# The image's stores ahead of the second third's terms and the block diagonals in the SyncE queue

## The chip, the cores and the metric

The kernel runs on one NeuronCore of a Trainium2 chip. The metric is the device time of one execution in microseconds; lower is better. The time before is the median of three executions, 17914.78 us (17914.12 to 17920.44).

## The reference

64 images of 3 x 224 x 224 go through one block of a vision tower, all in float32. Each image is cut into 14 x 14 patches of 768 numbers, which a matrix turns into 192 features a token; a class token makes it 197 tokens an image, 12608 rows in all. Then follow a linear attention per image and a mixture of 16 experts per row:

```python
h = tok(x)                                     # patches @ W_lin + b_lin, class token in front
h = h + attn(layernorm(h))                     # scores (no softmax) = q k^T / sqrt(192), times v
y = mlp(xn, shared)                            # xn = layernorm(h)
for i in range(16):
    gate_feature = xn * pe[i] @ gate_w + gate_b
    gate_weight, gate_idx = top_k(gate_feature, 96)      # 96 of 192, sorted
    gate_weight = softmax(gate_weight)
    gathered = take_along_axis(xn, gate_idx, axis=-1)
    y = y + mlp(gathered * gate_weight, expert[i])       # silu(a) * b @ down
h = h + silu(layernorm(y) @ m1 + m1_b) @ m2 + m2_b
```

What costs the time is the sorted top 96 of 192 for 16 experts and every row, and the gather by the indices that it gives.

## The kernel before

**Phase A** computes the embedding and the attention of the first four images and leaves three things in DRAM: the rows `h1`, their normed form `x2`, and `x2` split into three bfloat16 parts.

**Phase B** works through the rows in 99 tiles of 128 tokens, one step per tile, steps 0 to 100. Three tiles are in flight: step k sorts tile k, gathers for tile k-1 and finishes tile k-2. In steps 0 to 59 one more image (number k+4) is embedded and attended beside them, so that its rows are in DRAM before the sort needs them. Steps 0 to 2 stand written out, steps 3 to 58 are a loop of two steps a turn, 59 and 60 stand written out, and the rest is a second loop.

A step is written out by hand for each engine, in 48 rounds (`UNITS`) on TensorE, ScalarE and GpSimd and 96 sort rounds on VectorE:

- **VectorE** does nothing but the sort (max8, find index, match replace: L1431, L1434, L1445) and a few small operations. It starts a step with the negated maxima (`nmax`, L1409). Of its waits three matter here: for the exponentials of round 2 (`rtotal`, L1416), for the deviation of the experts' sum (L1420), and for the deviation of the image's rows (`rdev_i`, L1474, two times a step).
- **TensorE, ScalarE and GpSimd** do the gather in the rounds: TensorE broadcasts the placed terms (`broadcast`, L859 and L860), ScalarE makes one-hot marks of them (`mark`, L1117), TensorE multiplies these by block diagonals of the tile's rows (`candidates`, L871), ScalarE copies the result (L1123), GpSimd masks it (L1321), and TensorE sums it (L884). Between these stand the experts' matrices, the gates of the next tile, and the image's seven stages.
- All that is not in the rounds' own banks goes through one PSUM bank, `p_misc`, whose users follow each other in a fixed order: each waits until ScalarE has copied out what the one before it left.
- **SyncE** issues every DMA, in one order.

The image's part: in round 0 TensorE embeds the image (`embed`, L968 and L969, 28 matmuls) and ScalarE copies it out to `h_i` (`keep_rows`, L1146). That copy overwrites what the stores of the image before have read, and so waits for them (`s_io`):

```python
if stage == EMBED:
    wait(act, s_io, 16 * 6 * k)
```

In round 1 the gathered rows of the tile before are transposed into the same bank (`batch`, L902). In rounds 31 to 35 GpSimd norms the rows and splits them in four parts of work, the last at L1355; it counts them in `s_ipart`.

SyncE's order in a step (`body`, L783): the x rows of the next tile; the placed terms of the last third of tile k-1 (cast by ScalarE in round 2); the shared and residual rows; the terms of the first third (cast in round 24); the output rows (L806, after the last MLP in round 34); the next image's patches (L757, needs the bank's `attend` in round 24); the terms of the second third (`place_terms(k, 1)`, L780 and L781, cast in round 42); two halves of the block diagonals of tile k (`load_diagonal`, L751, 24 DMAs each; the first needs the candidates of round 40, the second those of round 48); and the image's six stores (`store_image`, L766 to L768). TensorE waits for the first half of the diagonals before the first candidates of the next step (L867), which follow the embedding in its order, and for the second before the ninth.

Of the kernel before, what the change touches and what calls it, by code (L numbers as in the profile page):

```python
# [92 lines left out]
def with_image(k):  # L93

    return 0 <= k < INSIDE if isinstance(k, int) else looping["images"]
# [24 lines left out]
def wait(engine, semaphore, value):  # L120

    if isinstance(value, int) and value <= 0:
        return
    engine.wait_ge(semaphore, value)
# [314 lines left out]
def phase_b(nc, t, h1_dram, x2_dram, parts_dram, out):  # L439

    with ExitStack() as ctx:
# [164 lines left out]
        def steps(engine, body):  # L606


            for k in range(3):
                body(k, k % 2)  # L610
            looping["images"] = True
            with engine.Fori(3, INSIDE - 2, 2) as k:
                body(k, 1)
                body(k + 1, 0)
            body(INSIDE - 1, (INSIDE - 1) % 2)
            body(INSIDE, INSIDE % 2)
            looping["images"] = False
            with engine.Fori(INSIDE + 1, TILES - 1, 2) as k:
                body(k, 1)
                body(k + 1, 0)  # L620
            body(TILES, TILES % 2)
            body(TILES + 1, (TILES + 1) % 2)
# [3 lines left out]
        with ExitStack():  # L626
# [6 lines left out]
            with nc.Block() as block:  # L633
                @block.sync
                def _(sp):
                    for dst, src in loads:
                        sp.dma_start(dst, src).then_inc(s_w, 16)
                    sp.dma_start(pos_w, t["pos_w"]).then_inc(s_pe, 16)
                    sp.dma_start(posT[0:HALF, :], t["posT"]).then_inc(s_pe, 16)
                    sp.dma_start(pos_b, t["pos_b"]).then_inc(s_pe, 16)  # L640
                    sp.dma_start(raw_w, t["gate_w"]).then_inc(s_pe, 16)
                    for e in range(E):
                        sp.dma_start(gatew[HALF:HALF + 1, 1, e * D:(e + 1) * D], t["gate_b"]).then_inc(s_pe, 16)
                    sp.wait_ge(s_w, N_W)
# [55 lines left out]
        def sorts(k):  # L700
            return not isinstance(k, int) or k < TILES

        def gathers(k):
            return not isinstance(k, int) or 1 <= k <= TILES

        def finishes(k):
            return not isinstance(k, int) or k >= 2
# [29 lines left out]
        with nc.Block() as block:  # L737
            @block.sync
            def _(sp):
                sp.dma_start(xin[:], x2_dram[0:128]).then_inc(s_xin, 16)  # L740

                def load_diagonal(k, half):

                    span = slice(GROUPS // 2 * half, GROUPS // 2 * (half + 1))
                    wait(sp, s_cp, UNITS * k - GROUPS // 2 * (1 - half))
                    sp.sem_inc(s_held_sp, 1)
                    for m in range(SPLIT):
                        rows = parts_dram[m, bass.ds(128 * k, 128)].rearrange(
                            "(g t) (h l) -> t h g l", t=GROUP, l=LO)
                        for b in range(GROUP):  # L750
                            sp.dma_start(xbd[b * LO:b * LO + HI, m, span, b, :], rows[b][:, span]).then_inc(s_bd[half], 16)  # L751

                def load_patches(k):

                    wait(sp, s_ip, STAGES * k)
                    sp.sem_inc(s_held_sp, 1)
                    sp.dma_start(patches[:], t["patches"][bass.ds(LEAD + k, 1)]  # L757
                                 .rearrange("a p c n -> (a p) (c n)")).then_inc(s_ii, 16)

                def store_image(k):  # L760

                    sp.wait_ge(s_ipart, 4 * (k + 1))
                    sp.sem_inc(s_held_sp, 1)
                    for c, size in enumerate(CHUNK):
                        rows = bass.ds(TOKENS * (k + LEAD) + c * CHUNK[0], size)
                        sp.dma_start(h1_dram[rows], h_i[0:size, c, :]).then_inc(s_io, 16)  # L766
                        sp.dma_start(x2_dram[rows], x_i[0:size, c, :]).then_inc(s_io, 16)
                        sp.dma_start(parts_dram[:, rows].rearrange("m p n -> p m n"),  # L768
                                     parts[0:size, :, c, :]).then_inc(s_io, 16)

                def place_terms(k, c):

                    n = PARTS * k + c
                    sp.wait_ge(s_cast, 2 * (n + 1))
                    sp.sem_inc(s_held_sp, 1)
                    wait(sp, s_bp, UNITS * (k - 1) + GROUPS * (c + 1))
                    sp.sem_inc(s_held_sp, 1)
                    for half in range(2):
                        tokens = slice(64 * half, 64 * half + 64)
                        sp.dma_start(terms[c][0:64, half], digits[tokens]).then_inc(s_q, 16)  # L780
                        sp.dma_start(terms[c][64:128, half], squares[tokens]).then_inc(s_q, 16)  # L781

                def body(k, parity):  # L783
                    if sorts(k):

                        wait(sp, s_io, 16 * 6 * (k - 1 if with_image(k - 1) or with_image(k) else INSIDE))
                        sp.sem_inc(s_held_sp, 1)
                        sp.wait_ge(s_xtp, k + 1)
                        sp.sem_inc(s_held_sp, 1)
                        sp.dma_start(xin[:], x2_dram[bass.ds(128 * (k + 1), 128)]).then_inc(s_xin, 16)  # L790
                    if gathers(k):
                        place_terms(k - 1, PARTS - 1)
                    if gathers(k):
                        wait(sp, s_xsp, k - 1)
                        sp.sem_inc(s_held_sp, 1)
                        sp.dma_start(xsh[:], x2_dram[bass.ds(128 * (k - 1), 128)]).then_inc(s_xsh, 16)
                    if finishes(k):
                        wait(sp, s_o, k - 2)
                        sp.sem_inc(s_held_sp, 1)
                        sp.dma_start(h1t[:], h1_dram[bass.ds(128 * (k - 2), 128)]).then_inc(s_h1, 16)  # L800
                    if sorts(k):
                        place_terms(k, 0)
                    if finishes(k):
                        sp.wait_ge(s_o, k - 1)
                        sp.sem_inc(s_held_sp, 1)
                        sp.dma_start(out[bass.ds(128 * (k - 2), 128)], res[:]).then_inc(s_out, 16)  # L806
                    if with_image(k) and not (isinstance(k, int) and k == INSIDE - 1):
                        load_patches(k + 1)
                    if sorts(k):
                        place_terms(k, 1)  # L810
                        load_diagonal(k, 0)
                        load_diagonal(k, 1)
                    if with_image(k):
                        store_image(k)
                load_patches(0)
                steps(sp, body)
                sp.wait_ge(s_out, 16 * TILES)

# [738 lines left out]
```

## Time and profile before

| | before |
|---|---|
| median of three executions | 17914.78 us |
| the profiled execution | 17910.74 us |
| its span, first to last instruction | 17908.9 us |
| VectorE busy | 16973.5 us, 95% |
| TensorE busy (matmul) | 15319.5 us, 86% |
| ScalarE busy | 11956.7 us, 67% |
| GpSimd busy | 9435.0 us, 53% |
| mean granted TensorE clock | 0.937 |
| chain that ended last | VectorE 39%, TensorE 35%, ScalarE 9%, issue 7%, SyncE queue 5% |

Shares are averages over the whole span: the first 60 steps, with an image, and the rest, without one, are not alike, and the rows below look into both. In the rows PE is TensorE, DVE is VectorE, ACT is ScalarE, POOL is GpSimd and SPq is SyncE's queue; L and a number is a line of the kernel. The granted clock is a share of 2.4 GHz.

### The profile page before, as it was taken

The page shows a single profiled execution, that of the slowest core. Times are in us where ns is not written, and L with a number is a line of the kernel's source. Part 1 is how long each engine was busy: PE and PEld are TensorE (multiplying, and loading weights), DVE is VectorE, ACT ScalarE, POOL GpSimd, SP SyncE. Part 2 cuts the span into 40 slices and gives each one's busy share as a digit, 9 for nine tenths or more (in the row PEclk, how much of TensorE's full clock was granted, in tenths as well). Part 3 has the DMA queues.
Part 4 walks back from the last instruction along what each step waited for, and adds up shares of the span by engine and source line. Part 5 has one row for each costly group of instructions (what it writes and reads, how often), then busy time and mean ns, then how long its engine had stood idle before and what let it go on. Part 6 is the DMA issues. An engine that isn't in the chain of part 4 may idle for free.

```text
span 17908.9 us, 331871 instructions
## 1 busy us (share of the span) xinstructions
PE 15319.5 (86%) x67520; PEld 9060.1 (51%) x67520; DVE 16973.5 (95%) x92624; ACT 11956.7 (67%) x21916; POOL 9435.0 (53%) x9194
## 2 busy tenths in 40 slices
PE   4888888888888888888888888888888888888888
PEld 2555555555555555555555555445444454444445
DVE  6999999999999999999999999999999999999996
ACT  2666676666666666666666666666666666666666
POOL 1555555555555555555555555555555555555555
PEclk6999999999999999999999999999999999999999
DMA  1000000000000010101000000000000000000000
GB/s 41 21 18 20 19 20 19 20 20 19 21 19 21 17 22 17 22 17 22 17 21 18 20 19 17 14 14 12 14 14 14 15 12 14 14 14 14 12 14 11
DMA packets 750830, 317.62 MB, mean 18 GB/s; under 512 B 583923, under 2 KB 663635, under 8 KB 748179
## 3 DMA queue, kind: packets, MB, share of 16 engines
q1 hardware_dynamic: 748371, 291.80, 7.9%
q8 instruction: 693, 11.35, 0.3%
q14 instruction: 1766, 14.47, 0.3%
HBM read 91.59 MB, written 44.14 MB: 8 GB/s over the span
## 4 chain that ended last, share of the span: by engine, by line
DVE 39%; PE 35%; ACT 9%; issue 7%; SPq 5%; POOL 3%; DMA 1%; ACTq 0%; POOLq 0%; DVEq 0%; another core or an unknown queue 0%
DVE idx L1434 14%; DVE g L1445 13%; DVE w L1431 11%; PE acc L884 10%; PE p_cand L871 7%; SPq L751 4%; PE p_h L920 4%; PE p_misc L848 3%; PE p_y L932 3%; PE pair L859 3%; PE pair L860 2%; ACT w L1213 2%; ACT marks L1117 2%; ACT cand L1123 1%; POOL squares L1291 1%
## 5 line engine op out<-in xcount | busy, mean ns | idle before, releaser
L1321 POOL TENSOR_TENSOR cand<-marks,cand 128x512 f32<-128x512 bf16 x4752 | 5511.4, 1162 | 6254.9 <-ACT cand L1123 6249.0
L1434 DVE FIND_INDEX8 idx<-w,g 128x8 uint16<-128x192 f32 x19008 | 6458.1, 352 | 0.0
L1117 ACT ACTIVATE marks<-pair,slot_bias 128x1024 bf16<-128x1024 f32 x4752 | 5278.7, 1111 | 1269.9 <-PE pair L860 1254.3
L1445 DVE MATCH_REPLACE8 g<-w,g 128x192 f32<-128x192 f32 x17424 | 5839.8, 343 | 0.0
L1431 DVE MAX8 w<-g 128x8 f32<-128x192 f32 x19008 | 5791.7, 346 | 0.0
L884 PE MATMUL acc<-cand,gather 128*128 128x512 f32 x9504 | 4942.1, 604 | 591.5 <-ACT gat L1129 305.8
L871 PE MATMUL p_cand<-marks,xbd 128*128 128x512 bf16 x14256 | 4005.6, 391 | 0.0
L1123 ACT ACTIVATE cand<-p_cand 128x512 f32<-128x512 f32 x4752 | 2817.7, 593 | 17.3 <-PE p_cand L871 17.3
L884 PEld LDWEIGHTS acc<-cand,gather 128*128 128x128 f32 x9504 | 1800.0, 193 | 1459.5 <-POOL cand L1321 439.0
L859 PE MATMUL pair<-terms,pick 128*128 128x512 bf16 x4752 | 1887.4, 397 | 607.4 <-ACT marks L1117 497.9
L871 PEld LDWEIGHTS p_cand<-marks,xbd 128*128 128x128 bf16 x14256 | 1427.1, 100 | 1802.2 <-issue 231.7
L920 PEld LDWEIGHTS p_h<-gwt,w_gu 96*96 96x96 f32 x12672 | 1556.3, 163 | 799.7 <-issue 796.4
L848 PE MATMUL p_misc<-gatew,xt 96*128 96x384 f32 (+1 forms) x3196 | 1326.2, 541 | 716.1 <-ACT gwt L1137 658.1
L860 PE MATMUL pair<-terms,pick 128*128 128x512 bf16 x4752 | 1872.9, 394 | 72.5 <-issue 72.5
L920 PE MATMUL p_h<-gwt,w_gu 96*96 96x128 f32 x12672 | 1645.8, 272 | 1.3 <-ACT act L1221 0.7
L932 PEld LDWEIGHTS p_y<-w_dn,act 96*128 96x128 f32 x6336 | 1132.0, 192 | 770.6 <-issue 744.7
L1316 POOL TENSOR_TENSOR act<-act 96x256 f32<-96x256 f32 x1782 | 1289.8, 724 | 367.7 <-ACT act L1221 367.1
L1220 ACT ACTIVATE act<-p_h 96x256 f32<-96x256 f32 x1782 | 677.6, 380 | 1174.0 <-PE p_h L920 1011.7
L1434 DVE MATCH_VALUE_LOAD idx<-w,g 128x8 f32 x19008 | 1385.3, 73 | 0.0
L1445 DVE MATCH_VALUE_LOAD g<-w,g 128x8 f32 x17424 | 1340.0, 77 | 0.0
L932 PE MATMUL p_y<-w_dn,act 96*128 96x192 f32 x6336 | 1303.2, 327 | 0.9 <-POOL act L1316 0.9
L848 PEld LDWEIGHTS p_misc<-gatew,xt 96*128 96x128 f32 (+1 forms) x3196 | 637.7, 209 | 1049.7 <-ACT gwt L1137 679.0
(154 smaller groups left out, 12537.5 us busy)
## 6 DMA issues: line engine op xcount, KB each, us to landing
terms<-digits SPq DMA_DIRECT2D x594, 128.0 KB, 2.3
terms<-squares SPq DMA_DIRECT2D x594, 128.0 KB, 2.3
xbd<-parts_scratch SPq DMA_DIRECT2D x4752, 3.0 KB
patches_b<-in_patches SPq DMA_DIRECT2D x60, 591.0 KB, 3.8
xin<-x_scratch SPq DMA_DIRECT2D x100, 96.0 KB, 2.0
xsh<-x_scratch SPq DMA_DIRECT2D x99, 96.0 KB, 2.1
h1t<-h_scratch SPq DMA_DIRECT2D x99, 96.0 KB, 2.0
out_rows<-res SPq DMA_DIRECT2D x99, 96.0 KB, 1.7
```

Of the source, the lines that this page charges most:

```text
L848: mm = nc.tensor.matmul(p_misc[:, 0:2 * D], xt[0:HALF + f, f, :], gatew[0:HALF + f, f, 2 * q * D:2 * (q + 1) * D], start=f == 0, stop=f == 1)
L859: nc.tensor.matmul(pair[:, 0, :], pick[:, grp, :], terms[c][:, half, 0, :], start=True, stop=True)
L871: mm = nc.tensor.matmul(p_cand[:, u % 2, :], xbd[:, m, u % GROUPS].rearrange("p a b -> p (a b)"), marks[u % RING][:, 0, :], start=m == 0, ...
L884: nc.tensor.matmul(acc[:, :], gather[:, first:first + 128], cand[u % DEEP][:], start=grp == 0, stop=grp == GROUPS - 1).then_inc(s_acc, 1)
L920: mm = nc.tensor.matmul(p_h[0:HALF, m * 128:(m + 1) * 128], w_gu[:, e, m * HALF:(m + 1) * HALF], gwt[(e // BATCH) % 2][:, e % BATCH, :], s ...
L932: mm = nc.tensor.matmul(p_y[:, 0:D], act_s[b % 2][:, 0, f * 128:(f + 1) * 128], wd, start=b == 0 and f == 0, stop=b == BLOCKS - 1 and f == 1)
L1117: nc.scalar.activation(marks[u % RING][:], pair[:], ACT.Relu, bias=slot_bias[:], scale=-1.0).then_inc(s_hot, 1)
L1123: nc.scalar.activation(cand[u % DEEP][:], p_cand[:, u % 2, :], ACT.Copy).then_inc(s_cs, 1)
L1321: nc.gpsimd.tensor_tensor(cand[u % DEEP][:], marks[u % RING][:, 1, :], cand[u % DEEP][:], ALU.mult).then_inc(s_kept, 1)
L1431: nc.vector.max(tops[i], feats[i]).then_inc(s_sort, 1)
L1434: op = nc.vector.max_index(idx[:, 2 * pair + i, 8 * r:8 * r + 8], tops[i], feats[i])
L1445: nc.vector.match_replace(feats[i], tops[i], feats[i], LOWEST).then_inc(s_sort, 1)
```

## The change

The image's six stores, with their wait for GpSimd's split, move in SyncE's order from the end of the step to the place right behind the next image's patches, ahead of the second third's terms and both halves of the block diagonals. No other engine's program changes.

```diff
                     if with_image(k) and not (isinstance(k, int) and k == INSIDE - 1):
                         load_patches(k + 1)
+                    if with_image(k):
+                        store_image(k)
                     if sorts(k):
                         place_terms(k, 1)
                         load_diagonal(k, 0)
                         load_diagonal(k, 1)
-                    if with_image(k):
-                        store_image(k)
```

## Rows read from the trace of the kernel before

**Rows 1.** Timeline of DVE: start us, us, instruction, [idle before]; the steps' first instruction.

```profile
5943.81 0.33 DVE L1409 TENSOR_SCALAR nmax<-w 128x16 f32<-128x16 f32 x1
...
6304.98 0.33 DVE L1409 TENSOR_SCALAR nmax<-w 128x16 f32<-128x16 f32 x1
...
12734.17 0.17 DVE L1409 TENSOR_SCALAR nmax<-w 128x16 f32<-128x16 f32 x1
...
13079.00 0.17 DVE L1409 TENSOR_SCALAR nmax<-w 128x16 f32<-128x16 f32 x1
```

**Rows 2.** Waits of DVE in step 32: total us, times, longest us.

```profile
DVE rstd_b L1420 <- ACT sd_b L1252: 4.2, 1, 4.2
DVE rtotal L1416 <- ACT w L1213: 2.1, 1, 2.1
DVE rdev_i L1474 <- ACT dev_i L1161: 1.6, 1, 1.6
```

**Rows 3.** Waits of ACT over the whole span.

```profile
ACT h_i L1146 <- DMA parts_scratch<-parts_b: 546.6, 56, 11.7
...
ACT h_i L1146 <- PE p_misc L969: 23.0, 3, 8.1
```

**Rows 4.** Waits of PE over the whole span.

```profile
PE p_misc L902 <- ACT h_i L1146: 262.5, 55, 7.5
```

**Rows 5.** Timeline of SyncE's queue, end of step 32 and start of 33.

```profile
6086.25 0.33 SPq L757 DMA_DIRECT2D patches_b<-in_patches  x1
6107.25 0.49 SPq L780 DMA_DIRECT2D terms<-digits  x1
...
6110.01 26.52 SPq L751 DMA_DIRECT2D xbd<-parts_scratch  x48
...
6139.26 0.33 SPq L768 DMA_DIRECT2D parts_scratch<-parts_b  x1
```

**Rows 6.** Timelines of ACT and PE, start of step 33 (odd).

```profile
6141.49 0.33 ACT L1146 ACTIVATE h_i<-p_misc 99x192 f32<-99x192 f32 x1 [7.52 <-DMA parts_scratch<-parts_b]
...
6132.16 0.59 PE L860 MATMUL pair<-terms,pick 128*128 128x512 bf16 x1 [2.88 <-issue]
...
6138.47 0.56 PE L969 MATMUL p_misc<-row_base,row_kind 2*98 2x192 f32 x2
...
6142.27 1.09 PE L902 MATMUL p_misc<-ident_b,w 128*96 128x128 f32 x4 [2.06 <-ACT h_i L1146]
```

**Rows 7.** Timeline of POOL, the last part of the split in step 32.

```profile
6084.13 1.05 POOL L1355 TENSOR_TENSOR parts_b<-qt_rest,parts_b 99x192 bf16<-99x192 f32 x2
```

**Rows 8.** Timelines of ACT and PE, start of step 32 (even).

```profile
5959.71 0.33 ACT L1146 ACTIVATE h_i<-p_misc 99x192 f32<-99x192 f32 x1 [10.89 <-DMA parts_scratch<-parts_b]
...
5962.65 1.11 ACT L1117 ACTIVATE marks<-pair,slot_bias 128x1024 bf16<-128x1024 f32 x1 [0.25 <-PE pair L860]
...
5952.08 0.56 PE L969 MATMUL p_misc<-row_base,row_kind 2*98 2x192 f32 x2
...
5960.50 1.09 PE L902 MATMUL p_misc<-ident_b,w 128*96 128x128 f32 x4 [6.67 <-ACT h_i L1146]
```

**Rows 9.** Timelines of ACT and PE, start of step 31 (odd).

```profile
5780.68 0.33 ACT L1146 ACTIVATE h_i<-p_misc 99x192 f32<-99x192 f32 x1 [8.12 <-PE p_misc L969]
...
5783.26 1.11 ACT L1117 ACTIVATE marks<-pair,slot_bias 128x1024 bf16<-128x1024 f32 x1
...
5780.07 0.57 PE L969 MATMUL p_misc<-row_base,row_kind 2*98 2x192 f32 x2
```

**Rows 10.** Windows: stretch, busy us of each engine (instructions), PEclk, DMA share, GB/s.

```profile
5959.60:5962.60 3.00, 2.10 (x7) 1.07 (x8) 3.00 (x18) 2.70 (x7) 0.75 (x2) 0.50 0.11 31
5780.70:5783.70 3.00, 2.79 (x16) 1.43 (x15) 3.00 (x17) 3.00 (x8) 0.88 (x2) 1.00 0.14 36
```

**Rows 11.** Timelines of DVE and POOL in step 32: a reciprocal and its use.

```profile
5982.39 0.15 DVE L1474 RECIPROCAL rdev_i<-dev_i 99x2 f32<-99x2 f32 x1
...
5988.11 0.99 POOL L1334 TENSOR_SCALAR x_i<-h_i,nmu_i,rdev_i 99x192 f32<-99x192 f32 x2
```

## The prediction, made before the changed kernel was run

> **What bounds the kernel now.** I read the page first, then the waits engine by engine, then single steps in the timeline. On the page VectorE is busy for 95% of the span and TensorE for 86%, which looks like a kernel bound by VectorE's sort. The waits say otherwise for the first 60 steps, the ones with an image. VectorE starts a step at 5943.81 and the next but one at 6304.98: 361.17 us for two steps, 180.6 each. Of the steps without an image, two take from 12734.17 to 13079.00: 344.83 us, 172.4 each [rows 1]. So a step with an image is 8.2 us longer than what VectorE alone needs (give or take its two small reciprocals), and VectorE spends that time waiting: in step 32 it waits 2.1 us for the exponentials, 4.2 us for the experts' deviation and 1.6 us for the image's, 7.9 us together, each time for ScalarE [rows 2]. In these steps the ring of TensorE, ScalarE and GpSimd through the 48 rounds sets the pace, and VectorE follows.
>
> That ring has one large hole. ScalarE's first image instruction, the copy of the embedding (L1146), waits in 56 steps for the image before it to be stored, 546.6 us in all [rows 3]. TensorE stands still with it: 262.5 us, in 55 steps, before the transposes of L902, which want the same PSUM bank [rows 4].
>
> The SyncE queue shows why the stores are late. Its order is: terms of the second third (from 6107.25), 48 issues for the two halves of the block diagonals (6110.01, for 26.52 us, so until 6136.5), and only then the six stores, the last at 6139.26 [rows 5]. ScalarE starts at 6141.49, 2.2 us after that issue [rows 6]. The data had been there for 51 us: GpSimd's last split (L1355) began at 6084.13 and lasted 1.05 us [rows 7].
>
> **The change, part by part.** Nothing is added or dropped; six DMA issues and one semaphore wait per step with an image move ahead of four terms issues and 48 diagonal issues.
>
> *Where the stores land now.* SyncE has issued the next image's patches at 6086.25 and has nothing to issue until 6107.25, 20.7 us later [rows 5]. The split is over at 6085.2 [rows 7], so the wait for it is met when the queue comes to it. Six issues at the spacing of the diagonals' (26.52 / 48 = 0.55 us) take 3.3 us: done by about 6090, landed 2.2 us later, 15 us before anything else is due in the queue. The terms and the diagonals keep their times, because they wait for ScalarE's cast at round 42 and not for the queue. The next step's x load, which stood behind the stores, comes up to 3.3 us earlier; nobody waits for it. The moved cost is nothing as long as that 20.7 us hole covers it; without it the terms would come 3.3 us later, and the diagonals with them. The first half of the diagonals is issued by 6110.01 + 13.3 = 6123.3, and TensorE uses it behind the embedding, which ends at 6139.03 [rows 5, 6], so even then 15.7 - 3.3 = 12 us remain, less the landing.
>
> *What the removed wait is worth.* Not its 546.6 us, since below it lies TensorE's embedding, for which ScalarE would wait anyhow. Step 32: the embedding ends at 5952.08 + 0.56 = 5952.64, ScalarE starts at 5959.71, so 7.07 us go [rows 8]. Step 33: 6138.47 + 0.56 = 6139.03 against 6141.49, 2.46 us [rows 6]. The odd step gains less because its loop jump makes TensorE late, while the SyncE path is no longer. What is late next is the embedding itself, and some steps already show that end: in step 31 ScalarE started 0.04 us after the embedding (5780.07 + 0.57 against 5780.68) [rows 9], one of three waits put down to L969 [rows 3]. Nothing else stood in the way there.
>
> *Sum over the steps.* TensorE's own idle time before L902 was 6.67 us in step 32 and 2.06 us in step 33, in both 0.40 us less than what goes [rows 6, 8]. Over all steps: 262.5 + 55 x 0.40 = 284.5 us [rows 4].
>
> *A second term, the clock.* Between the copy and the second mark after it (the third of its step) lie 5962.65 - 5959.71 = 2.94 us in step 32, but 5783.26 - 5780.68 = 2.58 us in step 31 [rows 8, 9], 0.36 us less. The granted clock tells the two apart: 0.50 in the 3 us from 5959.6, after TensorE had idled for 6.67 us, and 1.00 from 5780.7, where it had not [rows 10]; that is 1.2 against 2.4 GHz. Without the hole TensorE does not idle there. I take 0.36 us for the 28 even steps (10 us) and for about half of the odd ones, whose hole is short (5 us): 15 us. Its bounds are 0 and 55 x 0.36 = 20 us. The Trainium skill, "TensorE: Matmul & The Clock Gate", Part 1, says that the throttled clock is the default and that activity releases it; the rows agree in direction. A sum that takes no notice of this rule is 284.5 us, one with it 299.5.
>
> *Does VectorE let it through?* In an even step the ring comes 7.07 + 0.36 = 7.43 us earlier against VectorE's start. VectorE can come earlier by its own waits, 2.1 + 4.2 + 1.6 = 7.9 us [rows 2]. So 0.5 us of waiting is left at its last wait, and the ring still sets the pace. Inside the step there is one place where the ring in turn needs VectorE: GpSimd norms the image's rows (L1334) at 5988.11 with the reciprocal that VectorE finished at 5982.39 + 0.15, 5.57 us before [rows 11]. GpSimd comes 7.43 us earlier, VectorE only by the 2.1 us of its first wait: 5.57 - 5.33 = 0.24 us remain. Tight, but it holds; if it gave way by some tenths, an even step would lose these tenths. In the odd steps the gain is far below both margins.
>
> Total 284.5 + 15 = 299.5 us. The profiled execution took 17910.74 us (span 17908.9), so 17611.2; the median of the runs shown, 17914.78, is 4.0 us above it, and I forecast **17615 us** for the median, 1.7% less.
>
> **Rivals.**
> (a) *The odd steps give nothing.* Every odd step but the first begins with a loop jump, and TensorE then idles for want of instructions (2.88 us before L860 in step 33) [rows 6]; ScalarE may have such a hole too, hidden under the copy's wait, and it would come to light now. Then only the even steps count: 28, and steps 3 and 59, which have no jump before them and are taken like even ones: 30 x 7.43 = 223 us, and the time is 17692. For it: odd steps are where the holes differ. Against: step 31 is odd, and ScalarE ran there without a hole from the embedding on [rows 9].
> (b) *VectorE takes over early.* If its real margin in even steps is smaller than I read, say 2 us less because its own work stretches or because L1334 holds the ring, 28 x 2 = 56 us are lost: 17671. The floor from the other side is VectorE alone: 57 x 8.2 = 467 us of gain, 17447, but the ring cannot reach it, since the embedding stays ahead of the copy.
> (c) *Nothing changes.* The copy waits for something else that ends at the same time: 17915. Against: in step 31, with a late embedding, the copy starts at once [rows 9], and in step 33 it starts 2.2 us after the last store's issue [rows 5, 6].
> (d) *Slower.* SyncE is held at the stores' wait because GpSimd's split ends late, and terms and diagonals queue behind it. It decides from the point where the split ends over 21 us later than now plus the 14 us or so that the diagonals have; a split 45 us late would cost 10 us a step, 570 us, less the 300 gained: 18185. The Trainium skill, "DMA: Bandwidth & Descriptors", Anatomy of one DMA, speaks for this form: a DMA's semaphore wait is served on the issuing sequencer before dispatch, so what stands behind it waits too. Against it: the split ends before the queue gets there [rows 5, 7], and both are timed by the same rounds.
>
> **How the numbers follow.** The forecast has 0.80, (a) 0.07, (b) 0.08, (c) 0.03, (d) 0.02. Own range of the forecast: 0 to 20 us for the clock term, and some 15 us to both sides for the odd steps, whose holes differ (0.04 us in step 31, 2.46 in step 33). The range asked for reaches down to 17580 (all of the clock term, and more hidden in the odd steps) and up to 17680, which takes in (b): 17580 to 17680. A run is told from no change beyond 0.2%, 36 us. Forecast, (a) and (b) are all faster by more: 0.95; within 0.2%: 0.03; slower: 0.02.
>
> **What would show it.** In the profile after: the six stores issued right behind the patches, about 50 us before the step's end. The row of L1146 waiting for the stores gone, and a row of L1146 waiting for L969 in its place, near 60 times and about 546.6 + 23.0 - 284.5 = 285 us. L902's wait for L1146 gone. Two steps with an image at about 361.2 - 10.2 = 351 us; the steps without an image unchanged at 344.8. VectorE's three waits down from 7.9 to under 1 us in even steps. The granted clock near 1.00 after the copy. The prediction is wrong if L1146 waits for a DMA still, if ScalarE shows new idle time for want of instructions or on VectorE, or if the diagonals (L871 of rounds 1 and 9) are waited for.

## The result, and the profile after

The changed kernel takes 17604.35 us (median of four runs, 17603.38 to 17606.91) against 17914.45 us for the kernel before (17912.99 to 17920.44): 310 us less, a ratio of 0.9826 with the 95% interval [0.9809, 0.9844]. I had forecast 17615.

The engines do the same work, and only SyncE in another order. On the page of the changed kernel (engine, busy us, share of the span, instructions) TensorE's busy time fell by 108 us though it issues the same instructions, while its mean granted clock rose from 0.937 to 0.942; VectorE's, ScalarE's and GpSimd's moved by 14 us at most:

```profile
span 17601.6 us, 331871 instructions
...
PE 15211.6 (86%) x67520; PEld 9016.6 (51%) x67520; DVE 16966.7 (96%) x92624; ACT 11951.7 (68%) x21916; POOL 9448.9 (54%) x9194
...
DVE 40%; PE 40%; ACT 9%; issue 6%; POOL 4%; ACTq 0%; POOLq 0%; DVEq 0%; DMA 0%; another core or an unknown queue 0%
```

The last line is the chain of work that ended last, by engine: SyncE's queue held 5% of it before and does not appear now.

ScalarE's waits in the changed kernel have no row for the stores any more; against [rows 3] the copy at the start of a step waits for the embedding alone:

```profile
ACT h_i L1146 <- PE p_misc L969: 278.9, 58, 9.5
```

The SyncE queue in step 32 answers to [rows 5]. The stores follow the patches at once; terms and diagonals come at the same distance from each other as before:

```profile
5923.18 0.34 SPq L757 DMA_DIRECT2D patches_b<-in_patches  x1
5923.86 0.36 SPq L766 DMA_DIRECT2D h_scratch<-h_i  x1
...
5926.31 0.33 SPq L768 DMA_DIRECT2D parts_scratch<-parts_b  x1
5944.20 0.50 SPq L780 DMA_DIRECT2D terms<-digits  x1
...
5946.96 26.21 SPq L751 DMA_DIRECT2D xbd<-parts_scratch  x48
```

Step 32 of the changed kernel, ScalarE and TensorE in the timeline, answers to [rows 8]:

```profile
5796.99 0.33 ACT L1146 ACTIVATE h_i<-p_misc 99x192 f32<-99x192 f32 x1 [3.86 <-PE p_misc L969]
...
5799.58 1.11 ACT L1117 ACTIVATE marks<-pair,slot_bias 128x1024 bf16<-128x1024 f32 x1
...
5796.39 0.56 PE L969 MATMUL p_misc<-row_base,row_kind 2*98 2x192 f32 x2
...
5797.98 0.60 PE L902 MATMUL p_misc<-ident_b,w 128*96 128x128 f32 x4
```

The copy starts 0.04 us after the embedding's end (5796.95), where it was 7.07 before, and TensorE does not idle before L902. The second mark follows the copy by 2.59 us instead of 2.94. The granted clock (the figure before the last two) in the 3 us around the copy, once in an even and once in an odd step, is the full one, where it was 0.50 in the step of [rows 10] with the long hole:

```profile
5796.60:5799.60 3.00, 2.79 (x15) 1.32 (x15) 3.00 (x18) 2.61 (x8) 2.04 (x4) 1.00 0.12 7
5976.40:5979.40 3.00, 2.79 (x16) 1.43 (x15) 3.00 (x19) 3.00 (x8) 0.88 (x2) 1.00 0.12 33
```

Of VectorE's three waits in step 32, 7.9 us in [rows 2], this is all that is left:

```profile
DVE rdev_i L1474 <- ACT dev_i L1161: 0.7, 1, 0.7
```

The starts of VectorE's steps in its timeline answer to [rows 1]. Steps 32 and 33 take 6139.57 - 5788.12 = 351.45 us together, 361.17 before, and two without an image 344.60, 344.83 before:

```profile
5788.12 0.33 DVE L1409 TENSOR_SCALAR nmax<-w 128x16 f32<-128x16 f32 x1
...
6139.57 0.33 DVE L1409 TENSOR_SCALAR nmax<-w 128x16 f32<-128x16 f32 x1
...
12423.44 0.17 DVE L1409 TENSOR_SCALAR nmax<-w 128x16 f32<-128x16 f32 x1
...
12768.04 0.17 DVE L1409 TENSOR_SCALAR nmax<-w 128x16 f32<-128x16 f32 x1
```

**The ledger.** From the starts of L1409 in both traces I took every step's length. The 28 even steps of the loop (4 to 58) went from 182.03 to 174.32 us on average, the 27 odd ones (5 to 57) from 180.12 to 177.01, step 3 from 174.57 to 171.26 and step 59 from 179.95 to 172.16. That is 28 x 7.71 + 27 x 3.11 + 3.3 + 7.8 = 311 us. Steps 1 and 2 and those after 59 did not change; the very last, where nothing is sorted, gave 3.2 us back.

### The profile page after: what moved, and what is told of

The parts are those of the page before. It is cut to its first block, busy times and chain, and to the rows that moved or that the text cites. A ratio compares the mean times of both kernels' runs of the same rounds, so it can differ in the third digit from the quotient of the medians.

```text
span 17601.6 us, 331871 instructions
## 1 busy us (share of the span) xinstructions
PE 15211.6 (86%) x67520; PEld 9016.6 (51%) x67520; DVE 16966.7 (96%) x92624; ACT 11951.7 (68%) x21916; POOL 9448.9 (54%) x9194
## 4 chain that ended last, share of the span: by engine, by line
DVE 40%; PE 40%; ACT 9%; issue 6%; POOL 4%; ACTq 0%; POOLq 0%; DVEq 0%; DMA 0%; another core or an unknown queue 0%
DVE idx L1434 15%; DVE g L1445 14%; DVE w L1431 12%; PE acc L884 11%; PE p_cand L871 7%; PE p_h L920 4%; PE p_y L932 3%; PE p_misc L848 3%; PE pair L859 3%; PE pair L860 3%; ACT w L1213 2%; ACT marks L1117 2%; PE p_misc L968 2%; POOL squares L1291 1%; POOL squares L1294 1%
## 5 line engine op out<-in xcount | busy, mean ns | idle before, releaser
L859 PE MATMUL pair<-terms,pick 128*128 128x512 bf16 x4752 | 1865.7, 393 | 624.9 <-ACT marks L1117 517.7
L860 PE MATMUL pair<-terms,pick 128*128 128x512 bf16 x4752 | 1852.6, 390 | 70.7 <-issue 70.7
```

What stands on the lines that cost most here:

```text
L859: nc.tensor.matmul(pair[:, 0, :], pick[:, grp, :], terms[c][:, half, 0, :], start=True, stop=True)
```

## The experiments

Each was timed beside the kernel before on its own chip; the median of before was 17909.24, 17915.77 and 17908.13 us in the three groups (e1 to e4, e5 to u4, u8 and u4b).

**Which neighbour matters.** The stores behind the terms and ahead of the diagonals:

```diff
                     if sorts(k):
                         place_terms(k, 1)
+                    if with_image(k):
+                        store_image(k)
+                    if sorts(k):
                         load_diagonal(k, 0)
                         load_diagonal(k, 1)
-                    if with_image(k):
-                        store_image(k)
```

> The stores stand behind the second third's terms and ahead of both halves of the diagonals. Theory (ScalarE's copy waits for the stores, and what holds these is the 26.5 us of diagonal issues): in step 32 of the kernel before the terms are issued by 6109.7, so the stores land by about 6115, 24 us before the embedding ends; the diagonals come 3.3 us later and have 15 us of room. Time as after the change, 17604, within 10 us. Rival (the stores must be in the idle hole of the queue, or the diagonals' delay costs something): the 3.3 us of each step show, up to 57 x 3.3 = 188 us, 17790.

Measured: 17602.66 us, ratio 0.9830 [0.9815, 0.9845], the same as the change. Passing the terms is worth nothing; the 26 us of diagonal issues are all of it. The diagonals' delay of some 3 us cost nothing either.

**The two kinds of steps apart.** The stores early in odd steps alone, so that the wait at the start of even steps goes (e2), and the other way round (e3):

```diff
-                    if with_image(k):
+                    if with_image(k) and parity == 1:        # e3: parity == 0
                         store_image(k)
                     if sorts(k):
...
+                    if with_image(k) and not (parity == 1):
+                        store_image(k)
```

> The stores are early in odd steps alone, so the waits at the start of even steps go. Theory (each step gives its own hole, one after the other): 28 even steps at 7.39 + 0.36 us, less a little where VectorE is late: 28 x 7.7 = 216 us less than before, 17699. Rival (the steps are coupled, so a hole that is closed comes back as a wait on VectorE or the other hole): under 150 us less, over 17765.

> The stores are early in even steps alone, so the waits at the start of odd steps go. Theory: 28 odd steps at 2.5 us of hole, 0.2 of clock after it and 0.4 of a shorter embedding (its mean fell from 7.47 to 7.09 us), 3.1 us each and some us at both ends of the series: 90 to 100 us less than before, 17820. Rival (the shorter embedding of the odd steps comes from the even steps' hole, whose idle time throttles TensorE): 80 us less or under, 17835. With e2 the two must add up to the change's 310 us if the holes are independent.

Measured: e2 17693.23 us, ratio 0.9881 [0.9866, 0.9896], 216.0 us less; e3 17810.64 us, ratio 0.9948 [0.9933, 0.9963], 98.6 us less. The sum, 314.6, is the change's 310 within the spread of the chip's runs (e3's four lie between 17806 and 17825). The holes are independent. Not all of e3's 98.6 us come from steps with a loop jump: steps 3 and 59, which are odd and have none, gave 3.3 and 7.8 us. The rows of the copy's waits in both kernels (first e2, then e3; us in total, times, longest) show what is left in each:

```profile
ACT h_i L1148 <- DMA parts_scratch<-parts_b: 215.1, 25, 11.7
ACT h_i L1148 <- PE p_misc L971: 150.1, 33, 10.0
```

```profile
ACT h_i L1148 <- DMA parts_scratch<-parts_b: 315.2, 29, 11.6
ACT h_i L1148 <- PE p_misc L971: 167.7, 30, 8.1
```

The shorter embedding of the odd steps (mean 7.09 us after, 7.47 before) is 7.04 in e3 and 7.62 in e2. These means hide two kinds of steps. In the kernel before, 7 of the 27 odd steps with a jump have an embedding of 9.2 to 9.5 us and the other 20 have 6.81 in the mean; in the changed kernel none is over 7.5. In e2 there are 6 long ones and in e3 there are 4, although e3's odd steps have their stores early. What differs is TensorE's clock. Here are its rows at the start of step 33 of the changed kernel, then windows over its first and second half of the embedding, then one over the whole long embedding of step 31 in the kernel before:

```profile
5965.77 0.39 PE L859 MATMUL pair<-terms,pick 128*128 128x512 bf16 x1 [2.21 <-issue]
5968.77 0.58 PE L860 MATMUL pair<-terms,pick 128*128 128x512 bf16 x1 [2.61 <-issue]
5969.14 4.04 PE L968 MATMUL p_misc<-wlin_b,patches_b 128*99 128x192 f32 x12
...
5973.65 2.19 PE L968 MATMUL p_misc<-wlin_b,patches_b 128*98 128x192 f32 x12
```

```profile
5969.20:5972.20 3.00, 3.00 (x11) 2.69 (x11) 3.00 (x18) 1.11 (x1) 2.86 (x2) 0.50 0.13 12
5973.30:5976.30 3.00, 3.00 (x17) 2.25 (x18) 3.00 (x17) 0.00 (x0) 0.00 (x0) 1.00 0.05 5
```

```profile
5771.20:5780.60 9.40, 9.40 (x30) 7.03 (x29) 9.40 (x53) 1.11 (x1) 2.90 (x2) 0.53 0.27 62
```

Behind the two idle times of the jump (2.21 us before L859, 2.61 before L860) twelve matmuls take 4.04 us at a granted clock of 0.50, and the next twelve, of the same form but for one column of weights, 2.19 us at 1.00. In step 31 of before the clock stays near 0.50 for nearly the whole embedding, which takes 9.53 us. In even steps all 28 take 5.22 us. So the odd embedding is as long as the clock stays low in it; why it stayed low to the end in 7 steps of one kernel and in none of the other is not shown.

**The clock alone.** The kernel before, with TensorE kept busy in the even steps' hole; the results of the added matmuls are not used (`FILL` is 24):

```diff
+                            if r == 1 and parity == 0 and with_image(k) and gathers(k):
+                                wait(pe, s_cs, UNITS * (k - 1))
+                                for _ in range(FILL):
+                                    nc.tensor.matmul(p_cand[:, 1, :], xbd[:, 0, 0].rearrange("p a b -> p (a b)"),
+                                                     marks[0][:, 0, :], start=True, stop=True)
                             if r in BATCH_ROUNDS[2:]:
                                 batch(k, BATCH_ROUNDS.index(r), parity)
```

> The kernel before with 24 added matmuls of 512 columns in even steps, in TensorE's idle time ahead of L902 (5 of its 6.7 us), into a bank that is free; their results are not used. All holes stay. Theory (the idle time throttles TensorE, and its work behind the hole runs at 1.2 GHz): the second mark comes 2.58 us after the copy instead of 2.94, granted clock near 1.00 there, 28 x 0.36 = 10 us less than before, 17904. Rival (the 0.36 us come from something else that the hole brings, such as the order of the DMA landing and the copy): no change, 17914.

Measured: 17895.10 us, 14.1 less, but the ratio 0.9993 [0.9984, 1.0002] does not tell it from no change, and the total mixes several things, as the steps' lengths show below. The even steps of the trace answer the question. TensorE and ScalarE in step 32 of this kernel, then its granted clock:

```profile
5949.32 5.34 PE L1067 MATMUL p_cand<-marks,xbd 128*128 128x512 bf16 x24
5956.72 0.64 PE L903 MATMUL p_misc<-ident_b,w 128*96 128x128 f32 x4 [2.06 <-ACT h_i L1152]
...
5955.93 0.33 ACT L1152 ACTIVATE h_i<-p_misc 99x192 f32<-99x192 f32 x1 [11.46 <-DMA parts_scratch<-parts_b]
...
5958.51 1.12 ACT L1123 ACTIVATE marks<-pair,slot_bias 128x1024 bf16<-128x1024 f32 x1
```

```profile
5956.00:5959.00 3.00, 1.91 (x9) 0.88 (x10) 3.00 (x18) 3.00 (x8) 0.93 (x2) 0.87 0.07 23
```

The hole is still there (7.36 us in the mean of the even steps, 7.39 before), and the second mark comes 2.58 us after the copy in this step, 2.63 in the mean: the clock, 0.87 here against 0.50 in [rows 10], carries most or all of the 0.36 us. The even steps' mean length fell from 182.03 to 181.66, 28 x 0.37 = 10 us. The odd steps changed too, with no matmul added in them: they fell by 0.50 us in the mean, 13.5 us in all, and step 3 grew by 3.7 us. Their embedding took 5.81 us and their hole 6.58, where before it was 7.47 and 2.33, and the wait for instructions before the second broadcast is gone. An embedding that ends earlier is followed by a longer hole, since the copy waits for the stores all the same. Why the jump costs TensorE less in this kernel is open.

**The dose.** Eight more DMA issues of the diagonals' form into a spare tile, behind the diagonals, once in the kernel before, ahead of its stores (e5), and once in the changed kernel (e6):

```diff
                         load_diagonal(k, 1)
+                    if with_image(k):
+                        load_spare(k)      # 8 x sp.dma_start(spare[16 b:16 b + 12], rows[b][:, 0:8])
```

> The kernel before, with eight more issues of the diagonals' form (into a spare tile that nothing reads) between the diagonals and the stores: 8 x 0.55 = 4.4 us more ahead of the stores. Theory (ScalarE's copy ends with a queue of issues, each of which counts): every step from 3 to 59 becomes 4.4 us longer, 57 x 4.4 = 250 us, 18160 against 17909 on this chip, and L1146 waits 250 us more for the stores. Rival (the stores' landing or GpSimd's split is what ends the wait): no change.

> The changed kernel with the same eight issues behind the diagonals. Theory (nothing that waits stands behind the diagonals any more): no change from the change's 17604, within 10 us; the next x load comes 4.4 us later and has about 15 us of room. Rival (the queue is still near the path): some us a step, up to 250 us, 17854.

Measured: e5 18127.17 us, ratio 1.0118 [1.0101, 1.0135], 211 us more; e6 17606.34 us, ratio 0.9827 [0.9811, 0.9844], no change from the change. My size for e5 was 250. The queue of e5 shows the term that was off:

```profile
6225.95 25.95 SPq L753 DMA_DIRECT2D xbd<-parts_scratch  x48
6252.09 3.22 SPq L761 DMA_DIRECT2D spare<-parts_scratch  x8
6255.66 0.34 SPq L776 DMA_DIRECT2D h_scratch<-h_i  x1
```

The eight issues hold the queue for 6255.66 - 6252.09 = 3.57 us, 0.45 each and not 0.55, so 57 x 3.57 = 203 us of the 211. The time follows the dose with a slope of about one at the old place, and of zero at the new.

**A held queue on purpose.** The stores ahead of the first third's terms, so that SyncE stands at their wait for most of the step:

```diff
+                    if with_image(k):
+                        store_image(k)
                     if sorts(k):
                         place_terms(k, 0)
```

> The changed kernel with the stores still earlier, ahead of the first third's terms: SyncE now stands at their wait from the start of the step until GpSimd's split ends in round 35, and the terms, which are cast in round 24, come about 38 us later than before, behind them the output rows and the patches. This is my prediction's case (d) made on purpose. Theory (a held queue costs only what it passes on: the terms land by about 6094 on the scale of the kernel before, and ScalarE wants them gone in round 39, at about 6098): no change from 17604, within 15 us. Rival (a held queue costs what it is held for, or the float of round 39 waits): the wait shows as idle time of ScalarE at L1102, 1 us or more a step, 17660 or more.

Measured: 17606.16 us, ratio 0.9827 [0.9811, 0.9844]. SyncE's waits for the split in the changed kernel and in this one, over the whole span, and this one's queue in step 32:

```profile
SPq L763 <- POOL parts_b L1355: 66.0, 2, 35.4
```

```profile
SPq L763 <- POOL parts_b L1355: 6966.3, 60, 131.6
```

```profile
5924.97 0.55 SPq L768 DMA_DIRECT2D parts_scratch<-parts_b  x1
5925.90 0.88 SPq L780 DMA_DIRECT2D terms<-digits  x1
```

SyncE now spends 6966 us at this wait, time that in the changed kernel it spends at the waits behind it. The first terms come at 5925.90 instead of 5888.02, 38 us late, and the time does not move, because ScalarE wants that tile back only at 5934.78 (L1102, with no idle time before it). The terms of the second third (5943.96, against 5944.20 in the changed kernel) and the diagonals (5946.70, 5946.96) are not late at all. So a held queue cost nothing here, as nothing that it delayed was wanted yet; what late diagonals would cost, which was the price in the prediction's case (d), this run does not test.

**What is late next: the loop jump.** Four and eight steps a turn in the loops of the changed kernel (u4, u8), and four in the kernel before (u4b), in each on all engines:

```diff
-            with engine.Fori(3, INSIDE - 2, 2) as k:
-                body(k, 1)
-                body(k + 1, 0)
+            with engine.Fori(3, INSIDE - 4, 4) as k:
+                for j in range(4):
+                    body(k + j if j else k, 1 - j % 2)
```

> The changed kernel with loops of four steps a turn instead of two, the same work. After the change two steps of the image's loop take 174.3 + 177.0 = 351.3 us, the two that stand outside the loop (58, 59) 172.0 + 172.2 = 344.2. Theory (the loop jump is what is late next, through TensorE's want of instructions and its slow embedding behind it): 14 jumps fewer at 7.1 us = 99 us, and in the second loop, where VectorE is the bound, 10 fewer at 2.4 us = 24 us: 17604 - 123 = 17481. Rival (only VectorE's own jump of 2.4 us counts, since instructions have to be fetched anyway): 24 x 2.4 = 58 us, 17546.

> The changed kernel with eight steps a turn. Theory (each jump that is left in the image's loop costs about 7.1 us, in the second 2.4): 7 and 5 jumps fewer than with four steps, 50 + 12 = 62 us less than its 17484, 17422. Rival (VectorE alone is the bound once half of the jumps are gone, or longer bodies cost in other ways): under 30 us less, over 17454.

> The kernel before, stores at their old place, with four steps a turn. Theory (before the change the wait for the stores hides most of the jump, as SyncE's path to the copy has no jump in it that counts): its two steps outside the loop take 359.4 us against 362.2 for two in the loop, so 14 x 2.8 = 39 us, and 24 in the second loop: 63 us less, 17852 against 17915. So the change would be worth 368 us there, not 311. Rival (the jump costs the same before and after the change): 123 us less, 17792.

Measured: u4 17484.18 us, ratio 0.9759 [0.9742, 0.9775]; u8 17415.37 us, ratio 0.9724 [0.9708, 0.9740], the fastest of all, 189 us below the change alone (183 if each is taken against the kernel before on its own chip); u4b 17864.88 us, ratio 0.9976 [0.9966, 0.9985], 43 us less than before. So four steps a turn are worth 120 us after the change and 43 before it, where I had expected 63: the wait for the stores hid most of the jump. In the traces steps 3 to 59 became 94 us shorter after the change, 6.7 a jump, and 24 us shorter before it, 1.7 a jump, where I had 7.1 and 2.8; the steps behind them gave 24 to 25 us in both, as expected. Taken the other way, the change is worth 381 us in kernels with four steps a turn (388 if each is taken against its own chip's kernel before). In u8 a step with an image and without a jump takes 5884.48 - 5712.45 = 172.03 us:

```profile
5712.45 0.34 DVE L1411 TENSOR_SCALAR nmax<-w 128x16 f32<-128x16 f32 x1
...
5884.48 0.33 DVE L1411 TENSOR_SCALAR nmax<-w 128x16 f32<-128x16 f32 x1
```

That is 0.9 us above the 171.1 of a step without an image and a jump. The Trainium skill, "Runtime: NRT & Kernel Launch", Instruction fetch mechanics, says that a taken branch whose target lies outside the pages at hand breaks the sequential prefetch, and that the engine stalls until the target page has been fetched. The trace of the changed kernel agrees as far as it goes: TensorE idles for 2.21 and 2.61 us at the start of step 33 without a wait that the profile shows. With the slow embedding behind it (7.09 against 5.22 us) that adds up to 6.7 us, what a jump fewer gave in the first loop.

## Why the prediction was right, and where it was off

- *What bounds the kernel.* Right: the ring of the other engines set the pace in steps with an image, and VectorE's own work did not stand in the way. The even steps kept 0.7 us of waiting at VectorE's last wait where I had 0.5.
- *The stores' new place costs nothing.* Right: in the changed kernel the stores are issued as soon as the patches are, and e1, e6 and e7 move entries of the queue by 3 to 38 us without effect.
- *The hole, 284.5 us.* Right: the holes of steps 3 to 59 add up to 283 us in the trace before, and the embedding is what is late next. For step 32 I had 7.07 + 0.36 = 7.43 us; the even steps' mean was 7.39 + 0.36 = 7.75, and they became 7.71 shorter. The expectation of e3 counts 28 odd steps; there are 27 with a jump and step 59, whose hole is that of an even one.
- *The clock, 15 us.* Right in cause, by e4, and in size for the even steps (10 us). Among the odd steps the mean distance to the second mark fell from 2.81 to 2.58, 27 x 0.23 = 6 us. That half of the odd steps would have it was a guess that came out near.
- *The odd steps' embedding.* The step that missed: the prediction let the clock act behind the hole alone and held the embedding's length fixed at what it was. It fell from 7.47 to 7.09 us in the mean, 27 x 0.38 = 10 us, and that is the difference between 299.5 forecast and the 310 measured. The rows under e3 show that its length is a matter of the granted clock behind the loop jump, and that the mean fell because seven embeddings of over 9 us are gone; the other twenty had been shorter (6.81 us) than those of the changed kernel are. Step 31, from which I read that the embedding is what is late next, is one of the seven. None of the kernels with all stores early and two steps a turn (after, e1, e6, e7) has such a step, and before, e2, e3 and e5 have four to seven, but e4, with all stores late, has none over 8.5 us. So whether the change removed them or they fell away with the new timing is open.
- *Rival (a), nothing from the odd steps:* fallen. The 27 odd steps with a jump gave 3.11 us each, 84 us, and no hidden hole of ScalarE came to light. *(b), VectorE takes over:* fallen; L1334 did not hold the ring (GpSimd's waits for VectorE there are 69.3 us in the whole span, 65.0 before). *(c)* fell with the result. *(d)* fell with the profile after: SyncE waits for the split only in two steps (66.0 us), and terms and diagonals keep their places. e7 adds that a held queue alone costs nothing while there is room behind it.

## What to carry to other kernels

In a queue that serves several consumers, order the entries by when their result is wanted and count the issues that stand ahead: here 48 small DMAs are 26 us of queue before the next entry is issued. A wait on a transfer is worth what is left above the next thing that ends, here about 284 of 547 us, and the steps in which that other thing already ends last show it in the trace. A wait can hide another cost; when it goes, measure again what seemed cheap before, as the loop jumps here.

## What I had not expected of the hardware

- A DMA issue on SyncE holds the queue for 0.55 us in the diagonals (48 in 26.5 us) and for 0.45 us in the spare loads of the same size (8 in 3.57 us).
- A loop jump costs about 7 us where TensorE is on the path (94 us for 14 jumps fewer in the first loop), against 2.4 us where VectorE alone is the bound (24 us for 10 fewer in the second).
- The same 28 matmuls of the embedding take 5.22 us at full clock in even steps and 6.3 to 9.5 us in the odd steps of the kernel before, behind the loop jump; in step 31, with 9.53 us, the granted clock over them is 0.53.
